# Half-sums on VectorE alone, with the late batches' channel sums in the same instruction, and folds and source squares on ScalarE

## The diff under test

VectorE makes all half-sums, and GpSimd none. LATE is 8: for the last four pairs VectorE uses one instruction for each batch and half that also adds up its channels (accum_out), and the separate reductions are gone. The query's load has a semaphore of its own and its transposes and transform are first on TensorE; the row tables move from GpSimd's DMA queue to SyncE's, the mask to ScalarE's. GpSimd's small operations in the prologue (row mask, taps, edge, Qm) go to VectorE, the square of Q to ScalarE. ScalarE does the folds ahead of the root and the source squares (batch 0 at the head of the loop, batch 1 at the end of layer 0). ScalarE evicts all spectra, and VectorE makes both halves of the first Fw. Film and mask products on TensorE are moved around the first groups. w_min is loaded ahead of the film tables.

```diff
-LATE = 6
+LATE = 8
...
-        layer_early = [(n_sq[:], d["sq_norm_w"]), (n_s[:], d["s_norm_w"]), (w_min[:], tiles(d["mha_in_wT"]))]
+        layer_early = [(w_min[:], tiles(d["mha_in_wT"])), (n_sq[:], d["sq_norm_w"]), (n_s[:], d["s_norm_w"])]
...
 # GpSimd
-                for n in range(EARLY_PAIRS, PAIRS):
-                    pool.wait_ge(x_in[x_group(2 * n + 1)], 16)
-                    for par, op in enumerate((ALU.add, ALU.subtract)):
-                        nc.gpsimd.tensor_tensor(D[:, 2 * n:2 * n + 2, par, :], XT[:, 2 * n:2 * n + 2, 0, :],
-                                                XT[:, 2 * n:2 * n + 2, 1, :], op).then_inc(late_half_ok, 1)
...
-                pool.wait_ge(*ready("wT"))
+                pool.wait_ge(*ready("Fw0"))
...
-                filtered(0)
                 filtered(1)
...
 # ScalarE
+                act.dma_start(q16[:], d["cond"]).then_inc(q_in, 16)
...
-                for n in range(EARLY_PAIRS + 1):
+                for n in range(PAIRS - 1):
                     spectrum_out(n)
                 nc.scalar.activation(unused[:, 1:2], one[:], ACT.Sqrt)
+                act.wait_ge(early_in, 16 * len(layer_early))
+                for i in range(3 * NT):
+                    kt, part = divmod(i, 3)
+                    norm_w = n_s if part else n_sq
+                    nc.scalar.activation(w_min[:, kt, part * L:(part + 1) * L], w_min[:, kt, part * L:(part + 1) * L],
+                                         ACT.Copy, scale=norm_w[:, kt:kt + 1]).then_inc(fold_ok, 1)
                 act.wait_ge(*ready("prod"))
...
                 odd_half(0)
+                source_squares(0, dead_square)
...
 # TensorE
+                for n in range(2, 5):
                     spectrum(n)
...
+                for n in range(5, PAIRS - 1):
+                    spectrum(n)
+                pe.wait_ge(half_ok, PAIRS)
                 for par in range(NT):
                     m = nc.tensor.matmul(head_bank[:, 144 + par * LATE:144 + (par + 1) * LATE], FTh[:, par * P:(par + 1) * P],
                                          late_pm[:, par, :], start=True, stop=True)
...
 # VectorE
+                    if n < EARLY_PAIRS:
+                        for par, op in enumerate((ALU.add, ALU.subtract)):
+                            v = nc.vector.tensor_tensor(D[:, 2 * n:2 * n + 2, par, :], XT[:, 2 * n:2 * n + 2, 0, :],
+                                                        XT[:, 2 * n:2 * n + 2, 1, :], op)
+                    else:
+                        for b in (2 * n, 2 * n + 1):
+                            i = b - 2 * EARLY_PAIRS
+                            for par, sign in enumerate((1.0, -1.0)):
+                                v = nc.vector.scalar_tensor_tensor(out=D[:, b, par, :], in0=XT[:, b, 1, :], scalar=sign,
+                                                                   in1=XT[:, b, 0, :], op0=ALU.mult, op1=ALU.add,
+                                                                   accum_out=late_pm[:, par, i:i + 1])
                     v.then_inc(half_ok, 1)
...
-                for b in range(B - LATE, B, 2):
-                    v = late_sums(b, b + 2)
...
-                    if 0 <= n - FOLD0 < 3 * NT:
-                        fold_norm(n - FOLD0)
-                    if 0 <= n - (SQUARES0 - OWN * NT + 1) < OWN * NT:
-                        source_squares(n - (SQUARES0 - OWN * NT + 1))
```

More of the change, by code:

```diff
@@ L349, in build @@
             x_in = [sem1(f"x_in{i}") for i in range(len(X_ENDS))]
-            consts, step, pool_step = sem1("consts"), sem1("step"), sem1("pool_step")
+            consts, step = sem1("consts"), sem1("step")
             made_ps, done_dve = sem1("made_ps"), sem1("done_dve")
[L352 to L355, removed]
+            half_ok = sem1("half_ok")
+            D_ps, D_sb = sem1("D_ps"), sem1("D_sb")
+            z_ok, pdf_ok, Qsq_ok = (sem1(n) for n in ("z_ok", "pdf_ok", "Qsq_ok"))
             root_ok, th_ok = sem1("root_ok"), sem1("th_ok")
@@ L374, in build @@
             PAIRS = B // 2
-            MADE_BY_PE = ("head", "Q", "norm", "sign", "edge", "turns", "late", "qy", "data", "partner", "corr", "mean",
+            MADE_BY_PE = ("q", "Q", "head", "norm", "sign", "edge", "turns", "qy", "late", "data", "partner", "corr", "mean",
                           "pair", "a", "rec", "xsum")
-            DONE_BY_DVE = ("head", "width", "qpm", "Q", "z", "rest", "norm", "edge", "turns", "late_pm", "S", "S_all",
-                           "rhs", "ZZ", "u", "prod", "rec", "arg", "wT", "Fw0", "mask")
+            DONE_BY_DVE = ("q", "qpm", "Q", "width", "z", "Qm", "edge_pdf", "row_mask", "rest", "norm", "edge", "turns",
+                           "qy", "S", "S_all", "rhs", "ZZ", "mask", "u", "prod", "rec", "arg", "wT", "Fw0_odd", "Fw0")
             def product(name):
@@ L440, in _ @@
                     sp.dma_start(to, from_).then_inc(late_in, 16)
-                for loads, done in ((film_tables, film_in), (layer_early, early_in), (layer_src, src_in),
+                for loads, done in ((layer_early, early_in), (film_tables, film_in), (layer_src, src_in),
                                     (layer_bias, bias_in), (layer_srcT, srcT_in), (layer1, weights_in)):
@@ L553, in _ @@
                 nc.gpsimd.tensor_tensor(xb[:], filmG[:, :, 0], st[:, 6, :], ALU.mult).then_inc(xgb_ok, 1)
+                source_rstd(1)
             @block.scalar
             def _(act):
+                act.dma_start(q16[:], d["cond"]).then_inc(q_in, 16)
                 for to, from_ in small_tables:
                     act.dma_start(to, from_).then_inc(small_in, 16)
+                act.dma_start(m8[:], d["mask"]).then_inc(mask_in, 16)
                 def spectrum_out(n):
@@ L584, in _, with source_squares @@
                 nc.scalar.activation(e, e, ACT.Exp, scale=-0.1 / L ** 2).then_inc(th_ok, 1)
-                spectrum_out(EARLY_PAIRS + 1)
+                spectrum_out(PAIRS - 1)
+                def source_squares(b, dead):
+                    act.wait_ge(src_in, 16 * OWN)
+                    for tt in range(NT):
+                        nc.scalar.activation(dead[:, tt], src[b][:, tt, :], ACT.Square, scale=L ** -0.5,
+                                             accum_out=ms[:, b, 0, tt:tt + 1]).then_inc(src_ms_ok, 1)
                 def film_out():
                     act.wait_ge(film_in, ALL_FILM)
-                    act.wait_ge(film_ps, 1)
+                    act.wait_ge(film_ps, 2)
                     for ft in range(NT):
@@ L667, in _ @@
                 pe.wait_ge(head_in, 16)
-                pe.wait_ge(small_in, 16 * len(small_tables))
-                pe.wait_ge(consts, 2)
+                pe.wait_ge(q_in, 16)
                 for lt in range(NT):
[L671 to L680, removed]
+                    m = nc.tensor.transpose(head_bank[:, lt * B:(lt + 1) * B], q16[:, lt * P:(lt + 1) * P], head_eye[0:B, 0:B])
+                m.then_inc(made_ps, 1)
                 pe.wait_ge(*ready("qpm"))
@@ L685, in _ @@
                 m.then_inc(made_ps, 1)
+                pe.wait_ge(small_in, 16 * len(small_tables))
+                pe.wait_ge(rows_in, 16)
+                pe.wait_ge(consts, 2)
+                for i in range(2):
+                    nc.tensor.matmul(sums[:, i * KN:(i + 1) * KN], all_columns(one[0:1, :]),
+                                     widths[:, i * P:(i + 1) * P].rearrange("p (k b) -> p k b", k=KN)[:, :, 0],
+                                     start=True, stop=True)
+                nc.tensor.matmul(sums[:, 16:17], batch_rows, q16[:, 0:1],
+                                 start=True, stop=True)
+                nc.tensor.matmul(sums[:, 17:18], all_columns(one[0:B, :]), q16[:, 0:1],
+                                 start=True, stop=True).then_inc(made_ps, 1)
                 spectrum(0)
                 pe.wait_ge(pdf_ok, 1)
-                pe.wait_ge(*ready("Q"))
+                pe.wait_ge(*ready("z"))
                 nc.tensor.matmul(side_bank[:, 0:KN], all_columns(one[0:TAPS, :]), taps[0:TAPS],
@@ L706, in _ @@
                 m.then_inc(made_ps, 1)
-                for n in range(3, EARLY_PAIRS + 1):
+                for n in range(2, 5):
                     spectrum(n)
-                pe.wait_ge(*ready("late_pm"))
+                pe.wait_ge(sel_in, 16)
+                for par in range(NT):
+                    m = nc.tensor.matmul(ps[7][:, par * B:(par + 1) * B], pairs[:, par], Qm[:, par, :],
+                                         start=True, stop=True)
+                m.then_inc(made_ps, 1)
+                for n in range(5, PAIRS - 1):
+                    spectrum(n)
+                pe.wait_ge(half_ok, PAIRS)
                 for par in range(NT):
@@ L712, in _ @@
                                          late_pm[:, par, :], start=True, stop=True)
-                m.then_inc(made_ps, 1)
-                pe.wait_ge(sel_in, 16)
-                pe.wait_ge(Qm_ok, 1)
-                for par in range(NT):
```

(112 more changed lines are left out.)

76 lines of the change are left out of this document (18 added, 58 removed).

## What the kernel has to compute

```python
qfft = jnp.fft.fft(q, axis=-1)[:, None, :]
xfft = jnp.fft.fft(x, axis=-1)                       # x: (16, 256, 256)
s = jnp.pad(x.sum(axis=1), ((0, 0), (7, 7)), mode='edge')
for i in range(8):
    g = pdf / (pdf.sum() + 0.01)                     # 15 taps
    blur = conv(s, g); vfft = fft(broadcast(blur))
    mx = mean(vfft); my = mean(qfft)
    cov = (vfft - mx) * (qfft - my)
    a = sum((vfft - mx) ** 2); b = sum((qfft - mx) ** 2)
    w = 1.0 - exp(-abs(cov / (a * b + 0.001)) * 0.1)
    outs.append(abs(ifft(qfft * (1.0 - w) + xfft * w)) + x)
o = stack(outs); o = (o - mean) * rsqrt(var + eps) * gamma + beta
x = softmax(q . o) weighted sum of o over the 8 kernels
...
# layer 1: rmsnorm, film, self attention with rope, then
src = rmsnorm(seq_tokens, s_norm_w)                  # source squares; s_norm_w is folded into wk, wv
query = rmsnorm(tokens, sq_norm_w)                   # sq_norm_w is folded into wq
# cross attention, gate, gated feed-forward
```

## Baseline

| | |
|---|---|
| time, median of 3 runs | 442.23 us (442.18 to 443.09) |
| the profiled execution's own time | 441.67 us |
| its span, slowest core (all: 433.1 to 439.9) | 439.9 us |
| PE busy | 367.6 us (84%) |
| VectorE (DVE) busy | 321.0 us (73%) |
| ScalarE (ACT) busy | 277.6 us (63%) |
| GpSimd (POOL) busy | 178.0 us (40%) |
| chain that ended last | PE 36%, DVE 10%, ACT 3%, issue 2% of the span |

### One profiled run, no edit

The page is one execution under the profiler, slowest core; times in us unless marked ns, Lnnn a source line. Parts: engine busy times, 40 slices in busy tenths (PEclk is TensorE's granted clock), DMA queues, the critical chain, the costliest instruction groups (busy, mean ns, idle before and its releaser), DMA issues.

```text
span 439.9 us, 6137 instructions; the slowest of 8 cores (433.1 to 439.9 us)
## 1 busy us (share of the span) xinstructions
PE 367.6 (84%) x2206; PEld 283.8 (65%) x2206; DVE 321.0 (73%) x603; ACT 277.6 (63%) x520; POOL 178.0 (40%) x136
## 2 busy tenths in 40 slices
PE   2859987886688788799999869878987888889997
PEld 2325865665567666577899646556755666668885
DVE  1695899999999999998875686965776475424443
ACT  1527489998989999997553623654654664542332
POOL 2730599988899999973200020400005000000100
PEclk9969999999989999999895787999998899999999
DMA  8999400000000000000300000000000000000000
GB/s 204 306 261 324 141 0 2 0 0 1 1 1 0 1 0 0 2 0 2 107 1 0 1 1 1 0 2 1 0 3 1 1 0 1 1 0 1 24 2 24
DMA packets 9410, 15.67 MB, mean 36 GB/s; under 512 B 1794, under 2 KB 6420, under 8 KB 9124
## 3 DMA queue, kind: packets, MB, share of 16 engines
q1 hardware_dynamic: 9136, 15.07, 11.5%
q0 software_dynamic: 208, 0.19, 0.3%
q10 hardware_dynamic: 36, 0.02, 0.0%
HBM read 14.88 MB, written 0.52 MB: 35 GB/s over the span
## 4 chain that ended last, share of the span: by engine, by line
PE 36%; DVE 10%; ACT 3%; issue 2%; ACTq 0%; DVEq 0%
PE bank L1792 6%; PE bank L234 5%; DVE mx L2152 4%; PE bank L1670 3%; PE bank L1723 3%; PE bank L1805 3%; PE bank L1684 3%; PE bank L1641 2%; PE bank L1832 2%; PE bank L1776 2%; PE bank L1709 1%; DVE oT L2141 1%; PE bank L1627 1%; PE bank L1711 1%; DVE MB L2159 1%
## 5 line engine op out<-in xcount | busy, mean ns | idle before, releaser
L777 PE MATMUL bank<-D,Fw 128*128 128x256 f32 x256 | 65.3, 399 | 27.6 <-POOL Fw L507 27.4
L777 PEld LDWEIGHTS bank<-D,Fw 128*128 128x128 f32 x256 | 47.0, 193 | 45.2 <-POOL Fw L507 38.6
L519 POOL TENSOR_TENSOR y<-y,o 128x1024 f32<-128x1024 f32 x28 | 66.5, 2375 | 14.8 <-ACT y L608 14.3
L791 PE MATMUL bank<-D,Fw 128*128 128x256 f32 x256 | 60.7, 380 | 0.0
L507 POOL TENSOR_TENSOR Fw<-Fh,wT 128x1024 f32<-128x1024 f32 x31 | 60.2, 1942 | 1.1 <-PE bank L791 1.1
L1337 POOL TENSOR_TENSOR rstd<-mse,mhalf 128x2 f32<-128x2 f32 x6 | 4.3, 719 | 134.7 <-DVE mse L2232 68.0
L2152 DVE TENSOR_REDUCE mx<-bank 128x2 f32<-128x512 f32 x64 | 41.1, 685 | 17.1 <-PE bank L1684 16.5
L791 PEld LDWEIGHTS bank<-D,Fw 128*128 128x128 f32 x256 | 48.3, 191 | 7.5 <-DVE so L1035 1.0
L1476 ACT ACTIVATE o<-bank 128x512 f32<-128x512 f32 x64 | 37.4, 595 | 24.8 <-PE bank L1711 22.6
L1017 DVE SCALAR_TENSOR_TENSOR y<-bank,q_half,od 128x1024 f32<-128x1024 f32 x32 | 40.8, 1277 | 5.5 <-ACT od L603 2.7
L603 ACT ACTIVATE od<-bank,q_half 128x1024 f32<-128x1024 f32 x32 | 35.3, 1104 | 10.8 <-PE bank L777 10.8
(11 more groups left out here) (336 smaller groups left out, 741.8 us busy)
## 6 DMA issues: line engine op xcount, KB each, us to landing
o<-in_xT SPq DMA_DIRECT2D x8, 512.0 KB, 10.7
w_gu<-in_gu_wT SPq DMA_DIRECT2D x1, 2048.0 KB, 16.4
w_down<-in_down_wT SPq DMA_DIRECT2D x1, 1024.0 KB, 14.8
w_min<-in_mha_in_wT SPq DMA_DIRECT2D x1, 768.0 KB, 9.2
w_qkv<-in_qkv_wT SPq DMA_DIRECT2D x1, 768.0 KB, 12.7
filmW<-in_film_wT SPq DMA_DIRECT2D x1, 512.0 KB, 13.0
src<-in_fside SPq DMA_DIRECT2D x2, 256.0 KB, 7.9
srcT<-in_fsideT SPq DMA_DIRECT2D x2, 256.0 KB, 12.2
```

Of the source, the lines that this page charges most:

```text
L519: nc.gpsimd.tensor_tensor(o_place(n, 1).rearrange("p (k c) -> p k c", k=GK), y[:, n % 3, 1, :].rearrange("p (k c) -> p k c", k=GK), XT[:, ...
L777: m = nc.tensor.matmul(odd_bank[:, k * C:(k + 1) * C], Fw[:, n % 2, 1, k, :], D[:, b, 1, :], start=True, stop=True)
L791: m = nc.tensor.matmul(even_bank(n)[:, k * C:(k + 1) * C], Fw[:, n % 2, 0, k, :], D[:, b, 0, :], start=True, stop=True)
```

## A guess before measuring

VectorE, hindered by GpSimd, was taken to bound the prologue and the early loop, with ScalarE the next limit. Gains of 4 + 1 + 5 us less 0.5 for clock gave 442.2 - 9.5 = 432.7 us; predicted 432.5, range 426.5 to 438.

## Timing with the edit

Change in run time: -2.7%.

The changed kernel takes 430.72 us (median of 4; the kernel before 442.34 us beside it), a ratio of 0.973 (95% interval 0.9711 to 0.9749). Repeated later it took 430.13 us against 443.29 us, 0.9691 (0.9644 to 0.9738). Each ratio is with runs of the kernel before taken beside it. One of the four times of the first comparison, 444.31 us, was taken with one die at a lower clock and is left out of the ratio.

A forecast was written before the change was run, and what follows sets the result against it.

The forecast's parts named there:

- GpSimd's half-sums held VectorE up by 6.0 us in the prologue: Prologue: beside GpSimd's six half-sums a VectorE pair took 7.25 us instead of 1.25, a loss of 6.0 us.
- Sixteen new instructions at 0.4 us, 1.7 us more than what they replace: Prologue, VectorE: four pairs in the new form cost 6.4 us against 3.46 + 1.25 us before, 1.7 us more.
- The query loaded alone starts the chain about 1 us earlier: Start of the prologue: loading the query alone starts the chain perhaps 1 us earlier.
- The dropped channel sums count in full, as if VectorE's work alone set their spectrum: Prologue: dropping VectorE's three channel sums, 3.46 us, was counted whole in the prologue's net.
- 1 us more from the two evictions and the mask work that leave VectorE ahead of the first combination: Prologue, before the first combination: two evictions and the mask work leaving VectorE gain 1 us more.
- The prologue's net, 5 us: Prologue, before the filter loop: about 4 us net, with 1 us more from evictions and mask work.
- The folds and squares, 8.8 us of VectorE, give back about 6 us, less 1 us for ScalarE: Early loop: 8.8 us leave VectorE, only about 6 return as ScalarE becomes the limit; its source squares cost 1 us.
- 0.5 us lost to the clock in the second half: Denser second half: TensorE is granted less clock, which costs 0.5 us.

The follow-up runs named there:

- the sums made apart: Changed kernel with plain half-sums for all pairs and the eight late batches' channel sums by four separate reductions; 437.82 us, 0.9851 of the kernel before.
- spare half-sums: Changed kernel plus six GpSimd half-sums of x written to unused space; first try 0.9806 of the kernel before, second run 434.39 us, 0.9777.

## Review

### Why the prediction was right, and where its terms were off

The prediction said 432.5 us, with a range of 426.5 to 438; the kernel took 430.72 us. The main cause of the gain is that VectorE was relieved in two places. In the prologue GpSimd's half-sums no longer shut VectorE's out: put back, they made the channel sums' spectrum 6.1 us late. In the loop ten small instructions left VectorE for ScalarE: put back, they cost 5.8 us, and about half of their time on VectorE had been waiting for GpSimd. That the total came so near is in part luck, as several terms were off in both directions.

- *GpSimd's half-sums held VectorE up by 6.0 us in the prologue.* Right. On four of the eight cores of the kernel before one VectorE half-sum took 6.7 us instead of 0.7, on the other four 4.6 to 5.2 us. With six half-sums put back on GpSimd that nobody uses, the channel sums' spectrum came 6.1 us later and the kernel took 434.39 us against 430.13 us beside it.
- *Sixteen new instructions at 0.4 us, 1.7 us more than what they replace.* Right in kind, a little high: one every 0.34 us, 5.5 us in all, 0.8 us more than the 4.7 us of the reductions and the pair. (The estimate named half of a pair of 1.25 us; a new instruction has a quarter of a pair's elements, 0.31 us.) With the sums made apart the spectrum came 5.1 us later, and the start of the loop lost 6.0 of its gain of 6.5 us. The two halves of the prologue's change pay only together.
- *The query loaded alone starts the chain about 1 us earlier.* Too small: VectorE's first half-sum began at 8.2 us, before at 10.5 us (means of the cores), 2.3 us earlier. On the profiled core it then waited no longer for the query but 1.57 us for x.
- *The dropped channel sums count in full, as if VectorE's work alone set their spectrum.* This step failed. In the kernel before VectorE was done and idle for 2.0 us (mean of the cores) before that spectrum, until ScalarE had evicted the fifth pair, behind a TensorE that was granted 0.50 from 28 to 32 us on the profiled core. The changed kernel does not wait for that pair, and VectorE is never idle there. The prediction had no term for this wait. So the spectrum came 7.8 us earlier (34.2 to 26.4 us): 2.3 us from the start, 3.8 us from VectorE's work, which took 17.6 us from its first half-sum to its last in place of 21.4 us to its last reduction (predicted 2.8 to 3.3), 2.0 us from the wait, less 0.3 us for small operations in front of it. That the wait went with that pair is read from the traces; no run kept LATE at 6.
- *1 us more from the two evictions and the mask work that leave VectorE ahead of the first combination.* This step failed as put: from the weights to the first combination the cores with a full clock took 5.0 us in both kernels. 1.4 us came instead between the first and the fourth combination (14.8 to 13.4 us), 0.9 us of it on cores with a full clock; the film and mask products stood there in one piece in front of the second group's products.
- *The prologue's net, 5 us.* Measured 6.5 us. 7.8 us had been won at the channel sums; 1.3 us went on the way to the first combination, nearly all of it for a reason that the prediction placed only in the second half: TensorE's clock. Four cores that were granted 1.00 took 13.6 us for this way, the other four 15.3 to 16.9 us; before, seven took 13.3 to 13.9 us. Windows of the changed kernel from 32 to 36 and 36 to 40 us, first of core 0, then of core 1, PE first and the granted clock third from the end:

```profile
32.00:36.00 4.00, 4.00 (x14) 2.95 (x14) 1.68 (x7) 2.69 (x6) 0.00 (x0) 0.50 1.08 349
36.00:40.00 4.00, 3.28 (x9) 2.58 (x10) 1.29 (x2) 1.09 (x3) 1.91 (x1) 0.50 0.99 304
...
32.00:36.00 4.00, 2.39 (x15) 1.77 (x14) 2.43 (x8) 3.60 (x8) 0.00 (x0) 1.00 1.06 347
36.00:40.00 4.00, 4.00 (x24) 3.62 (x23) 0.81 (x1) 1.91 (x5) 2.76 (x2) 1.00 1.03 309
```

  Core 0 was granted 0.50, which is 1.2 of 2.4 GHz, after TensorE had been nearly always busy from 12 us on (4.00 of 4 us at 20 to 24, 3.73 at 24 to 28), and reached the first combination at 42.4 us. Core 1 kept 1.00 after the same work and was there at 39.2 us. In the kernel before the granted clock had fallen too, but mostly at 28 to 32 us (0.50 to 0.77), after TensorE's idle time behind VectorE's slow half-sum, and so ahead of the channel sums' spectrum.
- *The folds and squares, 8.8 us of VectorE, give back about 6 us, less 1 us for ScalarE.* The loop gained 6.6 us, of which 1.4 us are its head. Put back alone, the ten instructions cost the loop 5.8 us (438.37 us against 445.27 us for the kernel before beside it, so that only the prologue's gain was left); moved alone from the kernel before, they gave 4.1 us (440.38 us). So the predicted net of 5 us lies between. That the gain ends where ScalarE becomes the full engine fits the rows, 9.79 of 10 us against VectorE's 9.32 at 80 to 90 us; no run tested it.
- *0.5 us lost to the clock in the second half.* Measured 1.4 us, from the last combination to the end (242.0 us before, 243.4 after). In the first 40 us behind the last combination six cores of the kernel before were granted 0.95 or 0.96, and all eight of the changed kernel 0.90 or 0.91; in the next 40 us it was 0.83 on five cores before and on one in the changed kernel, and 0.75 to 0.80 on the others. What such a stretch costs is seen on cores of the same execution, which run the same instructions. In the changed kernel cores 1 and 2 from 320 to 340 us:

```profile
320.00:340.00 20.00, 16.77 (x153) 11.04 (x151) 11.47 (x29) 10.40 (x18) 2.38 (x3) 0.83 0.00 1
...
320.00:340.00 20.00, 16.33 (x171) 11.33 (x169) 13.91 (x33) 11.84 (x21) 2.19 (x2) 1.00 0.00 1
```

  Core 1 was granted 0.83 and took 244.6 us from the last combination to the end, core 2 had 1.00 there and took 241.6 us. Cores 4, 6 and 7 did as core 1, core 3 as core 2. So the lower clock is enough to account for the 1.4 us; that it does so alone, and why the changed kernel was granted less, was not tested.

The sum of the terms came to 9.5 us, the medians differ by 11.6 us: a start that was sized too small, a wait for ScalarE that the sum did not have, a loop's head that was put in the wrong place, and, the other way, more given back to the clock at two places.

### What to carry to other kernels

When an instruction of VectorE has very different lengths for the same shape (0.35 and 2.14 us; 0.68 and 6.7 us), lay GpSimd's instructions over it before anything else: help from GpSimd that reads two operands can cost VectorE as much as it saves. Here the six half-sums would have been about 3.8 us of VectorE's own work (three pairs of 1.28 us), and GpSimd's making them cost it 4 to 6 us. Taking such help back paid only because VectorE's own work shrank as well, by getting the half-sum and the channel sum from one instruction. The folds cost nothing on ScalarE in its idle time (first combination at 41.4 us with them, 41.7 us without). Look in the windows beforehand for the engine that will be the next limit. And before a term is counted, look whether the engine that it relieves is the one that the next step waits for.

### What the runs showed that was not expected

- How VectorE is kept out by six GpSimd instructions of the same size differs. In the kernel before GpSimd made all six without a gap (1.25 us each, 7.37 us) and one VectorE half-sum took up to 6.7 us. Beside the spare half-sums the two engines took turns, one instruction each, GpSimd's then at 1.3 to 1.7 us and VectorE's new ones at 1.48 us. The loss at the channel sums was still 6 us. What decides between the two patterns was not tried.
- The cores of one execution part in the prologue: in the changed kernel the channel sums' spectrum came between 25.5 and 28.0 us and the first combination between 39.2 and 44.8 us on the eight cores, the latter by the granted clock. The loop behind it took 140.1 to 140.2 us on each of them.
- One execution, that of the first kernel with spare half-sums, took 891.84 us, with every core at 706 to 890 us and a recorded clock of 1.0 throughout; the same kernel then took 434 to 437 us. Nothing in its code accounts for that.
